# Second attention of a token tower: query and key weights folded into one projection, one root call for two LayerNorms

### What is the reference?

```
h = tok_layers(x)                       # token attention, FFN, two global norms
n = _layernorm(h)
keys, queries, values = n @ Wk + bk, n @ Wq + bq, n @ Wv + bv
logits = queries @ keys^T               # masked above the diagonal
probs = softmax(logits, axis=1) / sqrt(128)
h2 = h + (n + probs @ values)
m = _layernorm(h2)
out = h2 + ffn(m)                       # FFN with weights merged by a gate of m
```

### Which lines change?

- Before the attention starts, TensorE forms the product of the key and query weights, and two bias columns and one scalar from the two biases. ScalarE writes them over the weights. The attention then projects once (to `k_s`) where it projected queries and keys, and the logits are `k_s` against the normalised input itself. What is left of the bias, a term for each key, is carried as column 129 of the value projection, and VectorE applies it to the maximum (`full_max`, `exp_bias` in place of `negate_max`).
- The mask is added first in each logits bank, in one matmul.
- VectorE aggregates the statistics of both LayerNorms in one step of a turn, near its end; GpSimd takes both pairs of roots in one call; VectorE's shift covers both.
- The normalisation of h by the global affine (`norm_h`) moves from ScalarE to GpSimd, that of h2 (`norm_m`) from VectorE to GpSimd, and writes its final place, so that the copy `keep_m` goes.
- The scaling of the values by the sums (`scale_v`) stays on VectorE.

```diff
 PE
+            pe.matmul(bank[0][:, 0:D], awkT, awqT, start=True, stop=True)
+            pe.matmul(bank[0][:, D:D + 1], awkT, abq, start=True, stop=True)
+            pe.matmul(bank[0][:, D + 1:D + 2], awqT, abk, start=True, stop=True)
+            pe.matmul(bank[0][:, D + 2:D + 3], abq.to_broadcast([P, P]), abk, start=True, stop=True)\
+                .then_inc(fold_pe, 1)
...
-                for k in range(2):
-                    pe.matmul(qk_b[:, k * T:(k + 1) * T], aw[:, k, :], nT[:, u, :], start=True, stop=True)
+                pe.matmul(qk_b[:, 0:T], awqT, nT_of(b), start=True, stop=True).then_inc(k_projected, 1)
 ACT
-                for k in range(2):
-                    ins = act.activation(qk_s[:, u, k, :], qk_b[:, k * T:(k + 1) * T], ACT.Identity,
-                                         bias=acol[:, k:k + 1])
+                act.activation(k_s[:, u, :], qk_b[:, 0:T], ACT.Identity, bias=abk).then_inc(k_copied, 1)
...
-            pipeline(act, [(norm_h, 0), (norm_n, 2), (copy_nT, 3), (copy_mT, 9), (exponentials_c, 5), (bias_qk, 4), (relu_gate, 10)], NB)
+            pipeline(act, [(norm_n, 2), (copy_nT, 3), (copy_mT, 9), (exponentials_c, 5), (bias_k, 4), (relu_gate, 10)], NB)
 DVE
+            def full_max(b, u):
+                dve.tensor_tensor(fullmax[:, u, :], rmax[:, u, :], v_s[:, u, :, D], add).then_inc(fullmax_ready, 1)
+            def exp_bias(b, u):
+                dve.tensor_tensor(nmax[:, u, :], v_s[:, u, :, D], fullmax[:, u, :], sub).then_inc(ncmax_ready, 1)
...
-            pipeline(dve, [(residual_c, 7), (shift_h, 2), (invert_sums_c, 6), (stats_h, 1), (scale_v, 6), (aggregate_h, 1), (column_max, 5), (stats_h2, 7), (negate_max, 5), (aggregate_h2, 7), (add_hn, 2), (norm_m, 8), (bias_v, 4)], NB, in_tail=merge_in_tail, tail=L_GATE)
+            for i in range(NB + L_GATE):
+                run(i, residual_c, 7)
+                if 0 <= i - 2 < NB + M_LAG:
+                    shift(i - 2)
+                run(i, invert_sums_c, 6)
+                run(i, stats_h, 1)
+                run(i, scale_v, 6)
+                run(i, column_max, 5)
+                run(i, stats_h2, 7)
+                run(i, full_max, 5)
+                run(i, add_hn, 2)
+                run(i, exp_bias, 5)
+                if 0 <= i - 1 < NB + M_LAG:
+                    aggregate(i - 1)
+                run(i, bias_v, 4)
+                if i >= NB:
+                    merge_in_tail(i)
 POOL
+            def norm_h(b, u):
+                pool.tensor_scalar(hT[:, u, :], z_all[:, b * T:(b + 1) * T], gaff[:, 0:1], gaff[:, 1:2],
+                                   ALU.mult, ALU.add).then_inc(hT_ready, 1)
+            def norm_m(b, u):
+                after(pool, shift_ready, b + M_LAG + 1)
+                for k in range(2):
+                    ins = pool.tensor_scalar(x13[:, b, k * P:(k + 1) * P], res2[:, b, k * P:(k + 1) * P],
+                                             rs[:, u, k + 2:k + 3], nm[:, u, k + 2:k + 3], ALU.mult, ALU.add)
+            def roots(t):
+                held_until(pool, aggr_ready, t + 1)
+                pool.tensor_scalar(ve[:, u, w], mv[:, u, w, 1], LN_EPS, None, ALU.add).then_inc(var_ready, 1)
+                pool.tensor_tensor(rs[:, u, w], ve[:, u, w], nhalf4[:, w], ALU.pow).then_inc(rstd_ready, 1)
...
+            for i in range(NB + 8):
+                run(i, norm_h, 0)
+                run(i, norm_m, 8)
+                if 0 <= i - 1 < NB + M_LAG:
+                    roots(i - 1)
```

More of the change, by code:

```diff
@@ L50 @@
     "ffn": (("W1", 512), ("W2", 512)),
-    "attn": (("aWq", 128), ("aWk", 128), ("aWv", 128), ("abq", 1), ("abk", 1)),
+    "attn": (("aWqT", 128), ("aWkT", 128), ("aWv", 128), ("abq", 1), ("abk", 1)),
     "later": (("gw1T", 128), ("gw2T", 8), ("gw2x", 128), ("gb1", 1), ("gb2x", 1),
@@ L55 @@
     "rows_early": (("bo", 128), ("ln_g", 128), ("ln_b", 128)),
-    "rows_late": (("abv", 256), ("fb2", 128)),
+    "rows_late": (("abv", 258), ("fb2", 128)),
     "tasks": (("tvb1", 512), ("tvb2", 128), ("gb2", 1), ("tv_ln_g", 128), ("tv_ln_b", 128)),
@@ L99, in lay_out @@
         "W2": tok["W2"].reshape(-1, P, P).transpose(1, 0, 2).reshape(P, -1),
-        "aWq": attn["Wq"], "aWk": attn["Wk"], "aWv": attn["Wv"],
+        "aWqT": attn["Wq"].T, "aWkT": attn["Wk"].T, "aWv": attn["Wv"],
         "abq": column(attn["bq"]), "abk": column(attn["bk"]),
@@ L106, in lay_out @@
         "bo": tok["bo"][None], "ln_g": ffn["ln_g"][None], "ln_b": ffn["ln_b"][None],
-        "abv": np.concatenate([attn["bv"], attn["bv"]])[None], "fb2": ffn["b2"][None],
+        "abv": np.concatenate([attn["bv"], np.zeros(1, np.float32)] * 2)[None], "fb2": ffn["b2"][None],
         "tvb1": ffn["tv_b1"], "tvb2": ffn["tv_b2"], "gb2": ffn["gfc2_b"][:, None],
@@ L166, in build @@
             nT = here("nT", [P, 2, T])
-            v_s = here("v_s", [P, 2, T])
+            v_s = here("v_s", [P, 2, 2, D + 1])
             vp_s = here("vp_s", [P, 2, T])
@@ L206, in build @@
         attn_in = sb("attn_in", [P, width("attn")])
-        aw = columns(attn_in, "attn", "aWq", "aWv").rearrange("p (k d) -> p k d", k=3)
-        acol = columns(attn_in, "attn", "abq", "abk")
+        awqT, awkT, awv, abq, abk = (columns(attn_in, "attn", n) for n in ("aWqT", "aWkT", "aWv", "abq", "abk"))
+        awvx = columns(attn_in, "attn", "aWv", "abq")
         later_in = sb("later_in", [P, width("later")])
@@ L221, in build @@
         lng = sb("lng", [P, 2, D])
-        maskT = sb("maskT", [P, P], BF16)
+        maskT = sb("maskT", [P, 2, P], BF16)
         ident_b = sb("ident_b", [P, P], BF16)
         nhalf = sb("nhalf", [P, 4])
+        nhalf4 = sb("nhalf4", [P, 4])
         qk_s = sb("qk_s", [P, 2, 2, T])
@@ L259, in build @@
         bn1 = sb("bn1", [P, 2, 2, 6])
[L260 to L263, removed]
+        mv = sb("mv", [P, 2, 4, 2])
+        ve = sb("ve", [P, 2, 4])
+        rs = sb("rs", [P, 2, 4])
+        nm = sb("nm", [P, 2, 4])
+        mv1, ve1, rs1, nm1 = (t[:, :, 0:2] for t in (mv, ve, rs, nm))
+        fullmax = sb("fullmax", [P, 2, 2])
         bn2 = sb("bn2", [P, 2, 2, 6])
-        mv2 = sb("mv2", [P, 2, 2, 2])
-        ve2 = sb("ve2", [P, 2, 2])
-        rs2 = sb("rs2", [P, 2, 2])
         ghsum = sb("ghsum", [P, NB])
@@ L298, in build @@
                              "z_ready"))
[L299 to L305, removed]
+        hT_ready, h_turned, bn1_ready, aggr_ready, var_ready, rstd_ready = (
+            sem(n) for n in ("hT_ready", "h_turned", "bn1_ready", "aggr_ready", "var_ready", "rstd_ready"))
+        shift_ready, n_ready, hn_ready, n_turned, nT_ready = (
+            sem(n) for n in ("shift_ready", "n_ready", "hn_ready", "n_turned", "nT_ready"))
+        fold_pe, fold_act, fullmax_ready = (sem(n) for n in ("fold_pe", "fold_act", "fullmax_ready"))
+        k_projected, v_projected, k_copied, v_copied, logits_ready = (
+            sem(n) for n in ("k_projected", "v_projected", "k_copied", "v_copied", "logits_ready"))
         cmax_ready, ncmax_ready, cprobs_ready, csum_ready, vp_ready, read_ready = (
@@ L308, in build @@
                              "read_ready"))
[L309 to L312, removed]
+        h2_ready, bn2_ready = (sem(n) for n in ("h2_ready", "bn2_ready"))
+        m_ready, m_turned, mT_ready, gate_ready, gate_summed = (
+            sem(n) for n in ("m_ready", "m_turned", "mT_ready", "gate_ready", "gate_summed"))
         tv2_rounded, tv2_split, gdiag_split = (sem(n) for n in ("tv2_rounded", "tv2_split", "gdiag_split"))
@@ L358, in build, with run, both @@
         BEFORE_BIASES = 4
+        M_LAG = 6
+        def run(i, stage, lag):
+            if 0 <= i - lag < NB:
+                stage(i - lag, (i - lag) % 2)
+        def both(t):
+            return slice(0 if t < NB else 2, 4 if t >= M_LAG else 2)
         def merge_bank(c):
@@ L374, in held_until, with nT_of @@
             eng.nop(nofuse=True)
+        k_s = qk_s[:, :, 1, :]
+        def nT_of(b):
+            return (nT[:, b % 2, :], qk_s[:, b % 2, 0, :])[b // 2 % 2]
         def skip(k, stage):
@@ L518, in _ @@
             partition_mean(0, 0)
+            pe.wait_ge(ld_attn, 16 * 2)
+            pe.wait_ge(qk_copied, NB)
+            pe.matmul(bank[0][:, 0:D], awkT, awqT, start=True, stop=True)
[3 more added lines that the diff above has]
+                .then_inc(fold_pe, 1)
             h_b, x4_b = bank[2:6], bank[6:8]
@@ L565, in _ @@
             partition_mean(1, 1)
-            pe.wait_ge(ld_attn, 16 * 2)
+            pe.wait_ge(fold_act, 4)
             h_b, t_b, qk_b, v_b, l_b, r_b, g_b = bank[0:2], bank[2], bank[3], bank[4], bank[5], bank[6], bank[7]
@@ L589, in turn_m @@
                 for k in range(2):
-                    mm = pe.transpose(t_b[:, T + k * P:T + (k + 1) * P], x13_s[:, u, k * P:(k + 1) * P], ident)
+                    mm = pe.transpose(t_b[:, T + k * P:T + (k + 1) * P], x13[:, b, k * P:(k + 1) * P], ident)
                 mm.then_inc(m_turned, 1)
@@ L594, in project @@
```

(125 more changed lines are left out.)

2 lines of the change are left out of this document (1 added, 1 removed).

### What did one profiled run look like?

The page is one execution under the profiler, slowest core; times in us unless marked ns, Lnnn a source line. Parts: engine busy times, 40 slices in busy tenths (PEclk is TensorE's granted clock), DMA queues, the critical chain, the costliest instruction groups (busy, mean ns, idle before and its releaser), DMA issues. The chain is left out here.

```text
span 302.5 us, 6182 instructions
## 1 busy us (share of the span) xinstructions
PE 268.0 (89%) x1814; PEld 242.0 (80%) x1814; DVE 245.3 (81%) x755; ACT 150.7 (50%) x419; POOL 167.4 (55%) x240
## 2 busy tenths in 40 slices
PE   5999999969999995278899999998999899999981
PEld 4899999957787873166789998887999899888881
DVE  1898888966578686458899998887779679999995
ACT  2165455652656446367689997643001544444410
POOL 0532236022857746653655553338879577777752
PEclk9999999997999999559999999999979999999997
DMA  7993000000000000000000000000000001111111
GB/s 209 388 437 155 2 1 0 3 0 2 0 0 1 2 2 0 0 0 2 1 0 4 0 4 0 3 1 2 0 2 0 2 0 35 38 35 37 36 55 52
DMA packets 6559, 11.44 MB, mean 38 GB/s; under 512 B 504, under 2 KB 5240, under 8 KB 6144
## 3 DMA queue, kind: packets, MB, share of 16 engines
q1 hardware_dynamic: 6528, 11.06, 10.1%
HBM read 8.96 MB, written 2.10 MB: 37 GB/s over the span
## 5 line engine op out<-in xcount | busy, mean ns | idle before, releaser
L1199 POOL TENSOR_SCALAR onehot<-z_all,res 128x256 fp32r<-128x256 int32 x16 | 14.8, 926 | 33.0 <-PE bank L465 25.8
L717 PE MATMUL bank<-w2m,z_all 128*128 128x128 f32 x256 | 31.2, 275 | 0.6 <-DVE z_all L1154 0.6
L717 PEld LDWEIGHTS bank<-w2m,z_all 128*128 128x128 f32 x256 | 29.9, 192 | 0.8 <-issue 0.8
L1238 POOL TENSOR_TENSOR hid_lo<-hid_act,hid_hi 128x512 fp32r<-128x512 f32 x16 | 20.7, 1296 | 17.4 <-ACT hid_hi L772 16.8
L848 ACT ACTIVATE z_all<-bank,b1m 128x256 f32<-128x256 f32 x32 | 13.4, 470 | 31.9 <-PE bank L707 31.9
L705 PE MATMUL bank<-w_hi,x_hi 128*128 128x256 f32 x64 | 19.5, 305 | 3.8 <-POOL x_lo L1300 3.0
L1300 POOL TENSOR_TENSOR x_lo<-w1m,x_hi 128x512 fp32r<-128x512 f32 x16 | 20.9, 1307 | 0.0
L984 DVE TENSOR_SCALAR hid_hi<-bank,nbvec 128x512 fp32r<-128x512 f32 x16 | 12.0, 747 | 10.2 <-PE bank L545 9.4
L746 ACT ACTIVATE probT<-bank 128x512 f32<-128x512 f32 x16 | 9.6, 597 | 19.5 <-PE bank L483 19.5
L738 ACT ACTIVATE prob<-bank,nmax 128x256 f32<-128x256 f32 x32 | 14.8, 471 | 7.4 <-DVE nmax L908 7.3
L642 PE MATMUL bank<-gdiag,tv 128*128 128x128 f32 x128 | 17.4, 294 | 1.2 <-DVE gdiag L1103 1.2
(11 more groups left out here) (229 smaller groups left out, 954.9 us busy)
## 6 DMA issues: line engine op xcount, KB each, us to landing
tv<-in_tv_W SPq DMA_DIRECT2D x2, 2048.0 KB, 18.0
out<-prob SPq DMA_DIRECT2D x16, 128.0 KB, 1.8
z_all<-in_x SPq DMA_DIRECT2D x1, 1024.0 KB, 9.2
later_in<-in_later SPq DMA_DIRECT2D x1, 647.0 KB
z_all<-in_x SPq DMA_DIRECT2D x2, 256.0 KB, 5.6
z_all<-in_x SPq DMA_DIRECT2D x1, 512.0 KB, 7.1
res<-in_ffn SPq DMA_DIRECT2D x1, 512.0 KB, 10.1
res<-in_tables SPq DMA_DIRECT2D x1, 261.5 KB, 2.9
```

The lines of the kernel that those rows point to most:

```text
L717: mm = pe.matmul(o_b[u][:, k * P:(k + 1) * P], hid2[:, u, f, k * P:(k + 1) * P], w2m[:, b, f, :], start=(f == 0), stop=(f == FCH - 1))
L1238: pool.tensor_tensor(hid_lo[:, f, :], hid_act[:, k, :], hid_hi[:, f, :].bitcast(F32), ALU.subtract).then_inc(lo_pool, 1)
```

### How long did it take before?

| what | value |
| --- | --- |
| time, median of 3 runs (lowest to highest) | 306.24 us (305.46 to 306.29) |
| the profiled execution: its time, its span | 304.25 us, 302.5 us |
| busy share of the span: TensorE, VectorE, ScalarE, GpSimd | 89%, 81%, 50%, 55% |
| busy in the stretch 172 to 180 us: TensorE, VectorE, ScalarE, GpSimd | 8.00, 7.93, 7.88, 4.43 us |
| granted TensorE clock, 124 to 132, 132 to 140, from 140 to 180 us | 0.50, 0.83, 1.00 of full speed |

### What happened to the run time?

New time over old: 1.0264, so slower.

| what | before | after |
| --- | --- | --- |
| time, median (lowest to highest) | 305.85 us (304.54 to 306.29) | 313.57 us (313.39 to 314.29) |
| span of the profiled execution | 302.5 us | 311.7 us |
| busy in 172 to 180 us: TensorE, VectorE, ScalarE, GpSimd | 8.00, 7.93, 7.88, 4.43 us | 7.24, 6.18, 5.89, 5.32 us |
| one turn in that stretch, shift to shift | 3.89 us | 4.32 us |

The ratio of after to before is 1.0264, with a 95% interval from 1.0227 to 1.0302: slower, and beyond the predicted range.

What follows compares the result with a forecast made beforehand. Three balanced engines bound the turn before; afterwards the loop over GpSimd's root would: 2.77 + 0.16 + 0.22 + 1.02 = 4.17, with handing over about 4.25 us against 3.89. Ten turns add 3.6 to 306.2: 309.5 us, range 303.5 to 312.5.

Steps and rivals of the forecast that it cites:

- the predicted range: Whole kernel: a time between 303.5 and 312.5 us, around the forecast of 309.5 us.
- The mechanism: Attention's full turns: the loop from shift through late aggregation and GpSimd's root closes once per turn, about 4.25 us against 3.89.
- the root of four columns: GpSimd's joint root call in each full turn: about 1.02 us, estimated from 563 ns for one column and 715 for two.
- the count of what the round trip touches: Attention: only the ten turns with four columns grow, by 0.36 us each, about 3.6 us together.
- the ten turns with four columns: Attention's turns whose joint root covers four columns: each 0.36 us longer, about 3.6 us in all.
- the ramp, the tail and the folding matmuls: Attention's first and last turns and the matmuls forming the folded weights: counted as nothing.
- what TensorE and ScalarE save becomes idle time: Attention's turns: a quarter of the projection's columns and two ScalarE passes over 256 columns saved, without shortening the turn.

### Why was the prediction wrong in size?

The main cause of the slower kernel is the round trip from VectorE's aggregation over GpSimd's root back to VectorE's shift, which closes once per turn. With the power in GpSimd's root call replaced by a multiplication, 0.20 us instead of 1.04, and nothing else touched, the kernel took 303.77 us instead of 313.57.

- **The mechanism was right.** The prediction said that the late, joint aggregation leaves only 0.71 us of VectorE's own work over the root, and that a turn becomes 4.25 us long instead of 3.89. Measured: 4.32 us, with VectorE idle for 0.91 us before the shift. It took the root of four columns for 1.02 us, from 0.56 for one and 0.72 for two; it took 1.04.
- **The step that failed is the count of what the round trip touches.** The prediction multiplied 0.36 us by the ten turns with four columns, 3.6 us, and counted the ramp, the tail and the folding matmuls as nothing, without a reason. In the profiled executions the attention became 6.0 us longer (95.5 us against 89.5). Of that, 4.4 us lie in the nine turns between the 7th and the 16th shift, 1.6 in the six turns before them, most of which have roots of two columns, and 1.2 ahead of the first shift; the tail gave 1.2 back. The folding matmuls did cost nothing that shows: with the folded weights alone the attention began at 121.25 us, before at 121.54. The round trip runs in the ramp, the first turns in which the pipeline fills, as well: 22 shifts went through it, and 18 of them waited for the root, 16.0 us in all, against 2.6 us in the kernel before. The first six turns took 20.96 us before, 22.51 after, and 19.60 with the multiplication in place of the power. A part of their loss may be the clock, as TensorE was at half clock until about 140.5 us instead of 134.7.
- **The rest lies outside the attention, and its cause is open.** The profiled execution after was 9.2 us longer than that before, and 3.2 us of this lie ahead of the attention and behind it, where TensorE was at half clock for 6.8 us twice instead of 3.4 us twice. The prediction had no term for it. No run tells whether the change lowers the clock. The kernel with the multiplication had the same two spells of 6.8 us, so they are no part of what the multiplication won back.
- **The fold was mispriced the other way.** The prediction said that what TensorE and ScalarE save becomes idle time. The folded weights alone, with the LayerNorms as before, took 301.45 us, 1.0% less than the kernel before (ratio 0.9861 to 0.9937). The full turns are no shorter (3.88 us); the first six take 18.56 us instead of 20.96. So the rearranged LayerNorms cost 313.57 - 301.45 = 12.1 us, not 3.6 (the two profiles, 12.9 us apart, show 9.2 of it in the attention), and the change hides a gain of 3 to 4 us.
- **Waits between VectorE and GpSimd were not counted.** Two of the nine turns between the 7th and the 16th shift took 5.30 us, because GpSimd starts a split of a task vector just behind the root and the shift, released by the same root, took 1.22 us instead of 0.16. By the Trainium skill, SBUF — State Buffer, section Who interferes with whom, a VectorE instruction with two SBUF inputs contends with a GpSimd instruction that reads SBUF, and the later one is blocked for the whole of the other; the trace agrees, with shift and split ending within 0.01 us of each other. The kernel before had one such turn, 5.15 us, where the negation of the maximum met a split, so the change adds less than 1 us by this in these nine turns. With the splits elsewhere in GpSimd's turn no shift was held, but two turns still took 5.29 us, since the scaling of the values then took 1.47 us instead of 0.51. By the same section of the Trainium skill a tensor-by-scalar operation can take the shared ports too, when its operands meet certain conditions, and the 1.47 us fit it. The time of that kernel, 313.5 us, was unchanged; its profile gained 1.9 us in the first six turns and lost 3.1 behind the attention, at a lower granted clock.
- **The start** lost 1.1 us, because the first normalisation of h by the global affine queues on GpSimd behind two splits of 1.26 us. With that normalisation back on ScalarE the first shift came 4.24 us after the affine instead of 5.36. The time, 311.88 us (310.43 to 314.56), can't be told from the changed kernel's.

Why the fold shortens the first turns was not tested. In the third of them TensorE is busy throughout, at half clock, in both kernels, and the turn takes 2.67 us instead of 3.53 with fewer matmuls. In the fifth and sixth no engine is full, and a shorter way from logits to logits fits there, with one pass of ScalarE over 256 columns less (0.47 us instead of 0.84); that is argued, not shown. With the fold, the roots in two calls and only the second normalisation moved to GpSimd, the kernel made a round trip of its own (330.65 us), so what the joint call, the late aggregation and the moved normalisation each cost by themselves is open.

### What carries over to other kernels?

When an operation is moved within an engine's turn, follow each loop through other engines that passes it, add what lies between sending and needing the answer, and compare that with the answer's time. Here VectorE's list became shorter, and the late request still made the turn longer. Count the loop in all turns that run it, the first and last ones too, where less other work covers it. A change of several parts is worth taking apart: here one part gained 3 to 4 us and another lost about 12.

### What did the runs show of the hardware that was not expected?

- The time of GpSimd's power grew with its columns, that of its multiplication did not: 0.56, 0.72 and 1.04 us for one, two and four columns of 128 partitions, where a multiplication of two or of four columns, put in the power's place, took 0.19 to 0.20 us.
- GpSimd's tensor-by-scalar operation on 128x128 f32 took 485 ns (mean of 32) as multiply and add, and 805 ns (median of 32) as subtract and multiply, each with two scalars per partition. Whether the operations or their operands make the difference was not tested. The first line is from the page of the kernel after, the second from the view by line of the kernel with the roots in two calls and the second normalisation on GpSimd (shortest, median and longest, in ns).

```profile
L1302 POOL TENSOR_SCALAR x<-res,rs,nm 128x128 f32<-128x128 f32 x32 | 15.3, 485 | 4.0 <-DVE nm L1062 4.0
```

```profile
L1301 POOL TENSOR_SCALAR x<-res,mv,rs x32: 791/805/902, 149.3 to 226.8; 128x128 f32<-128x128 f32 x32
```
